# An earlier flag comparison, warm products in strips, and counts of preceding tiles by doubling, in a fused attention and mixture-of-experts kernel

**Trace summary.** How to read it: one execution, slowest core, us unless ns; L and a number is a source line. 1 busy time by engine, 2 the same in 40 slices (tenths; PEclk the granted TensorE clock), 3 DMA queues, 4 the chain that set the end, 5 groups by cost and what they waited for, 6 DMA issues and landing times.

```text
span 338.2 us, 13857 instructions
## 1 busy us (share of the span) xinstructions
PE 321.5 (95%) x5571; PEld 170.3 (50%) x5571; DVE 238.2 (70%) x662; ACT 296.3 (88%) x530; POOL 205.9 (61%) x271
## 2 busy tenths in 40 slices
PE   4997989998999999999999999999999999999995
PEld 4675434333333365556555655455546555555443
DVE  7997678787389438983499637993398727993384
ACT  1895697999999999999999988999989998999990
POOL 8577600677776256667676764467735776668192
PEclk9997899999999999999999999999999999999999
DMA  6478499744256645655454834455552736520354
GB/s 177 93 220 257 142 199 162 233 134 155 88 137 190 112 131 152 149 162 125 136 128 140 189 104 112 128 119 168 106 167 86 167 117 151 158 60 19 103 165 125
DMA packets 71597, 47.90 MB, mean 142 GB/s; under 512 B 31238, under 2 KB 65350, under 8 KB 71515
## 3 DMA queue, kind: packets, MB, share of 16 engines
q1 hardware_dynamic: 67993, 41.33, 49.0%
q0 software_dynamic: 2272, 4.69, 4.0%
q10 hardware_dynamic: 1266, 0.98, 1.3%
HBM read 35.19 MB, written 11.98 MB: 139 GB/s over the span
## 4 chain that ended last, share of the span: by engine, by line
PE 71%; ACT 16%; DVE 9%; issue 2%; DMA 1%; ACTq 0%; DVEq 0%
PE ps L1575 24%; PE ps L1461 23%; ACT probs L878 13%; PE ps L1509 10%; PE ps L1522 5%; DVE ps L1059 4%; PE ps L1348 4%; ACT probs L882 2%; DVE xn_row L939 1%; PE ps L1542 1%; DVE toep L996 1%; DMA const_f<-in_consts 1%; PE ps L1354 1%; DVE absmax L1002 1%; PE ps L1525 1%
## 5 line engine op out<-in xcount | busy, mean ns | idle before, releaser
L878 ACT ACTIVATE probs<-ps 128x512 f32<-128x512 f32 x384 | 200.9, 616 | 16.2 <-DVE ps L1059 11.7
L1575 PE MATMUL ps<-q_aug,k_aug 128*32 128x512 bf16 x2048 | 151.8, 381 | 1.4 <-ACT probs L882 0.6
L1461 PE MATMUL ps<-probs,v_aug 128*32 128x512 f32 x1008 | 130.7, 594 | 4.9 <-ACT probs L878 4.9
L1575 PEld LDWEIGHTS ps<-q_aug,k_aug 128*32 128x32 bf16 x2048 | 52.5, 96 | 100.9 <-ACT probs L878 52.1
L1059 DVE SCALAR_TENSOR_TENSOR ps<-ps,ndelta,toep 128x256 f32<-128x256 f32 (+2 forms) x160 | 74.3, 513 | 27.9 <-PE ps L1575 26.3
L1059 DVE SCALAR_TENSOR_TENSOR ps<-ps,toep 128x384 f32<-128x384 f32 (+2 forms) x160 | 64.0, 449 | 19.0 <-PE ps L1575 16.5
L882 ACT ACTIVATE probs<-ps 128x1024 f32<-128x1024 f32 x64 | 62.8, 1032 | 6.7 <-PE ps L1575 6.7
L738 POOL TENSOR_TENSOR gated<-gv_sb 128x256 f32<-128x256 f32 x39 | 28.5, 731 | 48.8 <-DVE gv_sb L1201 48.1
L706 POOL DMA_INDIRECT xslot_dram<-xn_row,slot x32 | 31.3, 978 | 31.6 <-DMA xslot_dram<-free_rows 21.5
L712 POOL DMA_INDIRECT y_dram<-ytok,meta x39 | 39.2, 1006 | 14.6 <-DVE ytok L1212 9.1
L1461 PEld LDWEIGHTS ps<-probs,v_aug 128*32 128x32 f32 x1008 | 29.4, 110 | 31.7 <-ACT probs L878 11.6
(11 more groups left out here) (145 smaller groups left out, 227.6 us busy)
## 6 DMA issues: line engine op xcount, KB each, us to landing
w_ring<-in_w_t SPq DMA_DIRECT2D x39, 256.0 KB, 3.2
w_ring<-in_w_t SPq DMA_DIRECT2D x39, 128.0 KB, 2.6
q_aug<-parts_dram SPq DMA_DIRECT2D x144, 32.0 KB
k_aug<-parts_dram SPq DMA_DIRECT2D x45, 96.0 KB
toep<-ext_dram SPq DMA_DIRECT2D x4, 768.0 KB, 6.6
parts_dram<-room SPq DMA_DIRECT2D x8, 384.0 KB, 3.5
xslot_dram<-free_rows SPq DMA_DIRECT2D x4, 650.0 KB, 13.2
room<-xslot_dram SPq DMA_DIRECT2D x36, 64.0 KB
```

The lines of the kernel that those rows point to most:

```text
L878: act.activation(p[:, j2 * CHUNK:(j2 + 1) * CHUNK], ps[:, bank + j2, :], ACT.Exp, scale=QSCALE).then_inc(probs_ready, 1)
L1461: last = mm(ps[32 * h:32 * h + VROW, PV_BANKS[c], :], v_aug[:, b * BLOCKS + j, at:at + VROW], probs[:, (g % 2) * HG + h, j2 * CHUNK:(j2 + ...
L1575: last = mm(ps[strip:strip + 32, score_bank(it, g, h) + j2, :], k_aug[:, h, j * P + strip:j * P + strip + 32], q_aug[:, h, c * CHUNK:(c + ...
```

**Starting point.**

| what | value |
|---|---|
| time, median of 3 runs | 341.81 us (339.52 to 341.9) |
| the profiled execution | 339.98 us |
| its span in the profile | 338.2 us |
| PE busy | 321.5 us, 95% |
| ACT busy | 296.3 us, 88% |
| DVE busy | 238.2 us, 70% |
| POOL busy | 205.9 us, 61% |

**Computes.**

```python
xn = layernorm(x)                                   # x: [2, 1024, 128]
q, k, v = split_heads(xn @ W_qkv + b_qkv)           # 16 heads of 8
scores = q @ k.T / sqrt(8) + rel_bias[clip(i - j + 128, 0, 256)]
attn = softmax(scores) @ v @ W_out + b_out
topv, topi = top_k(xn @ Wg.T, 2)                    # 2 of 8 experts
w = softmax(topv)
ffn = sum over the two of w * ((silu(xn @ W1 + b1) * (xn @ W2 + b2)) @ W3 + b3)
out = x + attn + ffn
```

**Patch.** Four edits. VectorE does the comparison of the first batch's bound (`compare_bound`) before the splitting of chunk 2 and sets the flag directly after it, ahead of `largest`. ScalarE rounds both chunks' first parts (`save_qk`) before the middle parts (`save_mid`). In step 0 TensorE does four products of 32 rows in strips after each head in place of two products of 128 rows. The sums over preceding tiles, 15 products of shrinking width on TensorE, become one product with `earlier`, which VectorE fills by doubling, for which GpSimd clears one tile of two buffers.

```diff
@@ GpSimd, prologue
             pool.memset(onec[:], 1.0).then_inc(ones_ready, 1)
+            for i in range(2):
+                pool.memset(earlier[i][:, 0:1], 0.0).then_inc(earlier_clear, 1)
             pool.memset(ones[:], 1.0).then_inc(ones_ready, 1)
@@ ScalarE, prologue
             for n in (2, 3):
                 save_qk(n)
+            for n in (2, 3):
                 save_mid(n)
@@ VectorE, route()
+                dve.wait_ge(earlier_clear, 2)
...
+                dve.tensor_tensor(earlier[0][:, 1:TILES], onehot[:, 0, 0:TILES - 1, :], onehot[:, 1, 0:TILES - 1, :], ALU.add)
                 link(dve.tensor_tensor(mask[:], onehot[:, 0, :, :], onehot[:, 1, :, :], ALU.add))
-                link(dve.tensor_reduce(ntiles[:], mask[:].rearrange("p t e -> p e t"), AX, ALU.add))
+                dve.tensor_reduce(ntiles[:], mask[:].rearrange("p t e -> p e t"), AX, ALU.add)
+                for i, n in enumerate((1, 2, 4, 8)):
+                    src, dst = earlier[i % 2], earlier[(i + 1) % 2]
+                    if n > 2:
+                        dve.tensor_copy(dst[:, n // 2:n], src[:, n // 2:n])
+                    link(dve.tensor_tensor(dst[:, n:TILES], src[:, n:TILES], src[:, 0:TILES - n], ALU.add))
 
                 dve.tensor_copy(count_b[:], ntiles[:]).then_inc(mask_ready, 1)
@@ VectorE, prologue
             bias_room()
+            compare_bound(0)
             split(2)
-            compare_bound(0)
+            set_flag(0)
             largest(0)
-            set_flag(0)
             split(3)
@@ TensorE
+            def keep_strips_warm(bank):
+
+                for strip in range(0, P, 32):
+                    mm(ps[strip:strip + 32, bank, 0:P], ident[:, strip:strip + 32], ident, start=True, stop=True, tile_position=(0, strip))
@@ TensorE, rank_tokens()
                 mm(ps[:, GV_BANK, 0:TILES * EXPERTS], before[:], flat, start=True, stop=False)
-                for t in range(1, TILES):
-
-                    mm(ps[:, GV_BANK, t * EXPERTS:TILES * EXPERTS], ones[:], flat[:, 0:(TILES - t) * EXPERTS], start=False,
-                       stop=(t == TILES - 1))
+                mm(ps[:, GV_BANK, 0:TILES * EXPERTS], ones[:], earlier[0][:].rearrange("p t e -> p (t e)"), start=False, stop=True)
@@ TensorE, step(), in step 0
                         pe.wait_ge(rest_saved, 2 * NCH)
-                        keep_warm(WARM_UP_FIRST, WARM_BANKS[1])
+                        keep_strips_warm(WARM_BANKS[1])
```

More of the change, by code:

```diff
@@ L251, in layer_kernel @@
         count_b = sb("count_b", [P, EXPERTS], BF16)
+        earlier = [sb(f"earlier{i}", [P, TILES, EXPERTS], BF16) for i in range(2)]
         cmp = sb("cmp", [P, TILES * EXPERTS])
@@ L341, in layer_kernel @@
             sem("logit_ready"), sem("logit_saved"), sem("wdiff_ready"), sem("wexp_ready"))
+        earlier_clear = sem("earlier_clear")
         mask_ready, rank_ready, slots_ready, experts_ready = (
```

**Outcome.** The edit saved 0.58% of the run time.

The changed kernel takes 337.88 us (median of 20 runs, 337.0 to 341.86) against 340.2 us for the kernel before on the same chip (20 runs, 338.29 to 342.43): a ratio of 0.9942, 95% interval 0.9923 to 0.9962. The ratio goes by all runs and gives 2.0 us of 340.2; the medians alone differ by 2.3 us. The profiled execution took 338.67 us with a span of 336.9 us. Of ten later runs of the changed kernel one, at 343.93 us, was in a slower state, and what is said of those runs goes by the other nine.

What follows compares the result with a forecast made beforehand. It took start-up to be bound by TensorE's queue waiting for the flag, and late scatters to cap the gain: 3.8 less 0.4, cut to about 3.3 us, gives 338.3 us, range 335.8 to 340.9.

Steps and rivals of the forecast that it cites:

- Where the start is bound: Start-up, TensorE's queue: idles 2.04 us for the flag's comparison behind the splitting of chunk 2; logits start about 1.5 us earlier.
- The clock: TensorE after the shorter gap: clock holds instead of 0.57, giving 1.3 us in 16 products, about 0.5 in warm products.
- reaches the end: Attention: TensorE and ScalarE alternate without slack, so what the start-up gives or takes should reach the end almost whole.
- The size of the start's gain: Start-up: first scores near 31.2, 3 us earlier; ScalarE's stream starts 3.5 to 4 us earlier.
- its own terms for the first scores: Start-up on TensorE: logits about 1.5 us earlier, 1.3 us from their clock, about 0.5 us in the warm products.
- step 0 itself: Attention's step 0: four overlapping row-strips replace two full products per head; ScalarE's 0.89 us wait should go.
- ScalarE's wait of 0.89 us: Step 0, before ScalarE's long run: this wait should go with the row-strips.
- The doubling: Ranking: about 1.4 us more on VectorE, 0.6 us saved on TensorE, which waits for the mask: 0.4 us lost.
- The cap: GpSimd's scatters: clearing lands no earlier, perhaps 0.5 us later; scatters run past 103 us, cutting the gain to about 3.3.
- the slack: Between the end of GpSimd's scatters and what needs them: some 3.5 us, which caps the gain.
- its sum: Whole kernel: 3.8 us gained less 0.4 us, cut to about 3.3 us.
- The larger chance, 0.50: Whole kernel: chance of faster by over 1%; within 1% had 0.45, slower 0.05.

**Why the prediction was right or wrong.**

**The main cause of the outcome.** The change brought attention 5.2 us forward, and 2.0 us arrived. The rest was lost to transfers that did not move with it: the clearing of the slots, 2.6 MB in rows of 520 bytes, keeps the queues full until about 60 us. The lead over the kernel before's profile, event by event, shows two losses. The keys for the second of attention's 8 iterations queue with the clearing: TensorE waited 1.97 us for them, and the lead fell from 5.19 to 3.27 us. GpSimd's 32 scatters cannot start before the clearing has landed: VectorE waited 2.77 us for the first expert tile, and of 3.19 us of lead 1.80 were left at the end. That was shown from both sides. With the slots cleared in pieces of 2,080 bytes, the changed kernel took 335.82 us, a ratio of 0.9861 to the kernel before, and kept 4.0 of 4.2 us; the same edit in the kernel before took 340.65 us, a ratio of 1.0003. With the 15 products of the ranking put back in the changed kernel, the small and the large pieces took 341.62 and 336.09 us in one session.

**Where the start is bound: right.** The prediction said that TensorE idles 2 us for a flag that VectorE compares late, and that the comparison would finish near 26.7 and the splitting of chunk 2 near 28.1 us. They finished at 26.76 and 28.08, and the router's logits started 1.54 us earlier, where it said 1.5. With VectorE's new order and the new order of rounding alone, the fifth of attention's 64 groups came 4.22 us earlier at ScalarE.

**The clock: right in this profile, not always.** The prediction expected the clock to hold after the shorter gap. It stayed at 2.4 GHz through the logits, warm products and first scores, and the same 16 logits' products took 1.95 instead of 3.18 us. But with the same gap of 0.45 us the clock fell for a few microseconds in profiles of three other versions with the same start (with the larger pieces in the clearing, with the 15 products put back, and with both). With the larger pieces it was at 0.55 of full speed, and the lead in the fifth group was 4.21 instead of 5.18 us. So a drop costs about 1 us of lead. Where the lead reaches the end it costs that in time: with the larger pieces the three runs with a mean granted clock of 0.998 took 335.53 to 335.95 us, the one with 0.993 took 336.8. In the kernel as changed it can hardly be seen: seven runs at 0.998 or more and thirteen below have medians of 337.73 and 338.07 us.

**The size of the start's gain: too small.** It forecast first scores 3 us earlier and 3.5 to 4 us at ScalarE; they came 3.48 us earlier, and 5.2 us were measured at ScalarE in the fifth group. Of its own terms for the first scores, 1.5, 1.3 and 0.5 us, the runs gave 1.54, 1.23 and 0.71; they add up to 3.3 where it wrote 3. The term that was mis-sized most is step 0 itself: the four heads' scores and warm products began at 34.27 and gave way to the next group at 40.22 us before, and took from 30.79 to 33.55 in the changed kernel. Strips and full clock together more than halved them, while the prediction counted only ScalarE's wait of 0.89 us for them.

**The doubling: small where it acts, and not the loss that was forecast.** It forecast 0.4 us lost because TensorE would wait for the mask. TensorE did wait 0.51 us, and ScalarE's wait behind it grew from 0.96 to 1.09 us: 0.13 us. With the larger pieces in the clearing, the kernel with and without the doubling took 335.82 and 336.09 us. But with the clearing as it is, putting the 15 products back made the changed kernel slower: ratios of 1.0015 and 1.0031 to the kernel before in two sessions, against 0.9942 and 0.9966 with the doubling. In the second session's profiles the two versions began the second iteration 0.38 us apart. The one with the 15 products had just waited 3.52 us for the keys and then ran at 0.51 of full clock for 6 us, the other at 1.00. Why the version with the 15 products met the longer wait stays open.

**The cap: right place, wrong size.** It said that ScalarE's new order delays the stores of chunk 2, so that the clearing lands no earlier, that the scatters run back to back from it, and that their slack of "some 3.5 us" caps the gain at 3.3 us. The rounding of chunk 2's middle parts did start 1.66 us later (28.19 instead of 26.53) and the clearing was issued at 41.52 instead of 41.25 us. The first scatter came at 60.45 instead of 60.90 us, and the cap was there, but at 2.0 us. The failed term is the slack, for which the prediction shows no row. The last scatter took 5.20 us to land; in the kernel before it started at 102.8 us, and the rows were loaded from 108.97, so that by this estimate some 1 us was left. With the 0.45 us by which the first scatter moved, that comes close to the 1.47 us by which the first tile came earlier. The second iteration's keys, which cost 1.9 us of lead before the scatters cost anything, the prediction did not see at all. In this profile the two losses need not add up: the scatters' limit lies below what the keys had left, so that it would have stood without them (argued, not run).

**The number: close in part by luck.** The time of 338.3 us came close to 337.88 although the gain was 3.3 us by its sum and 2.0 by the ratio. The kernel before, taken as 341.81 us from three runs, was 340.2 over twenty, and 341.81 less 3.3 would have been 338.5. The larger chance, 0.50, was on faster by over 1%; the measured 0.6% lies in the class that had 0.45.

**What to carry to other kernels.**

A microsecond won at the start is worth what the slowest stream that starts on its own clock lets through. Before forecasting that a gain "reaches the end", list the transfers whose start does not depend on the part that gets faster, and read for each how long before its use it lands; here a clearing issued at 41.5 us, far from the change, decided over half the gain. The edit that frees such a stream, here larger pieces in the clearing, can be worth nothing alone (ratio 1.0003) and 0.8% behind the other change (0.9942 to 0.9861, two sessions), so it should be tried again after each change that moves the start.

**What the runs showed of the hardware that was not expected.**

A comparison and a multiplication of 16 numbers on VectorE took 0.98 and 1.08 us in the kernel before, while GpSimd subtracted 512 columns twice; a multiplication that reads one operand from PSUM (`ps`) was not held up beside the same GpSimd instruction. The rows, from its timeline, with GpSimd's:

```profile
27.23 2.27 POOL L646 TENSOR_TENSOR room<-toep,room 128x512 bf16<-128x512 f32 x2
27.24 0.14 DVE L1014 TENSOR_TENSOR okc<-ps,okc 16x1 f32<-16x1 f32 x1
27.42 0.98 DVE L1015 TENSOR_TENSOR okc<-okc 16x1 f32<-16x1 f32 x1
...
28.43 1.08 DVE L1016 TENSOR_TENSOR okc<-okc 16x1 f32<-16x1 f32 x1
...
87.38 0.15 DVE L1015 TENSOR_TENSOR okc<-okc 16x1 f32<-16x1 f32 x1
```

GpSimd's two instructions end at about 28.38 and 29.50 us, VectorE's two at 28.40 and 29.51. For the second flag, at 87.38 us, the same comparison took 0.15 us. Moved ahead of the splitting, while GpSimd ran short additions of about 0.4 us, they took 0.22 and 0.35 us. So some 1.5 us of the flag's delay was this blocking, and not only the order of the queue. The Trainium skill, page "SBUF — State Buffer", section "SBUF: two separate sides", has VectorE and GpSimd share a pair of ports by an exclusive lock, held for a whole instruction, when VectorE reads two operands from SBUF and GpSimd reads SBUF too; the trace agrees.

Clearing the same bytes in packets four times as long took 4.7 to 6.3 us to land instead of 12.8 (medians). With the short packets the landing moved by up to 3 us between profiles of the versions (first scatter at 60.45, 62.31, 63.00 and 63.49 us). The changed kernel's twenty runs spread over 4.9 us (337.0 to 341.86); with the long packets, four runs spread over 1.3 us (335.53 to 336.8). That the landing makes this spread is not shown: the kernel before, where the clearing had slack, spread over 4.1 us in twenty runs.

TensorE's clock also fell after waits in the middle of the kernel. TensorE stopped for 2.00 us near 60 us with the reorderings alone, and for 2.57 us in a second profile of the changed kernel; from 62 to 66 us the clock was then at 0.57 and 0.58 of full speed. In two profiles with the 15 products put back it waited 3.52 and 4.26 us for keys and was at 0.51 and 0.72 from 70 to 76 us. After the changed kernel's wait of 1.97 us it was at 1.00. A late transfer thus cost more than its wait: 16 scores took 1.90 us behind the wait of 3.52 us, and 1.05 us behind the one of 1.97.
